# Two expert stages: tokens turned by VectorE in 32x32 blocks that pass through DRAM

### What is the reference?

```python
x = x + _L0_attn_a_ref(_layernorm(x), ...)      # stage a
x = x + _L0_ffn_ref(_layernorm(x), ...)         # expert stage f1
x = x + _L0_attn_b_ref(_layernorm(x), ...)      # stage b
x = x + _L0_ffn_ref(_layernorm(x), ...)         # expert stage f2, same weights

def _L0_ffn_ref(hidden_states, gate_w, Wg, Wu, Wd, Ws_g, Ws_u, Ws_d):   # b, s, d = 8, 1024, 256
    cap = int(s * F_C / e)                                              # 128, e = 16 experts, 512 wide
    scores = jax.nn.softmax(jnp.einsum('bsd,ed->bse', hidden_states, gate_w), axis=-1).transpose(0, 2, 1)
    topk_w, topk_idx = jax.lax.top_k(scores, cap)
    x_tok = jnp.take_along_axis(hidden_states[:, None, :, :], topk_idx[..., None], axis=2)
    g = jnp.einsum('becd,efd->becf', x_tok, Wg)
    u = jnp.einsum('becd,efd->becf', x_tok, Wu)
    h = jax.nn.gelu(g, approximate=False) * u
    eo = jnp.einsum('becf,edf->becd', h, Wd) * topk_w[..., None]
    out = zeros.at[flat_idx].add(eo)                                    # scatter-add by token
    shared = (gelu(hidden_states @ Ws_g.T) * (hidden_states @ Ws_u.T)) @ Ws_d.T
    return out + shared
```

### What does the change do?

PE's transposes and the banks f_bank_t go. DVE turns each 32x32 block of a group's tokens in place (two transposes of 128x512 into blocks_t), at the start of the step before the one that uses them; SP stores blocks_t in DRAM (token_blocks) and reads it back by four DMAs, each of which fills 32 partitions of `lined` with blocks in their right places; ACT and DVE make the high and low parts from `lined`, at the same place in their order as before. The token loads of the shared groups and the gathers of the routed groups are issued one group earlier. At the start of a stage the loads stand ahead of the first store and placing, and the loads of expert 0's weights come behind the store and placing of group 1.

```diff
+        blocks_t = sb("blocks_t", [P, TH * D])
+        lined = sb("lined", [P, NB, KD, P])
...
-        t_bank = [bank(f"t{n}") for n in range(2)]
+        choice_bank = bank("choice")
...
+        def by_block(k):
+            return lined[:, :, k, :].rearrange("p b (t c) -> p b t c", c=SQ)
+        def split_of(xt, p, k):
+            return xt[:, p, k, :].rearrange("p (t b c) -> p b t c", b=NB, c=SQ)
...
+            def store_blocks(n):
+                sp.wait_ge(blocks_turned, n + 1)
+                sp.sem_inc(passed, 1)
+                sp.dma_start(blocks_out[:, :], blocks_t[:, :]).then_inc(blocks_stored, 16)
+            def place_blocks(n):
+                sp.wait_ge(blocks_stored, 16 * (n + 1))
+                sp.sem_inc(passed, 1)
+                if not (isinstance(n, int) and n == 0):
+                    for k in range(KD):
+                        sp.wait_ge(turned[k], n)
+                        sp.sem_inc(passed, 1)
+                w = KD * P
+                for a in range(NB):
+                    sp.dma_start(lined[a * SQ:(a + 1) * SQ, :, :, :].rearrange("r b k q -> r b (k q)"),
+                                 blocks_out.rearrange("(b r) (a x) -> a r b x", r=SQ, x=w)[a])\
+                        .then_inc(blocks_placed, 16)
+            def ahead(n, p, b, load=True, store_last=True, residual=True):
+                store_blocks(n + 1)
+                if load:
+                    load_tok(n + 3, 1 - p)
+                place_blocks(n + 1)
+                if store_last:
+                    store(n - 1, 1 - p, b - 1 + p)
+                if residual:
+                    load_res(n + 1, 1 - p)
...
+            store_blocks(0)
+            load_tok(2, 0)
+            place_blocks(0)
+            ahead(0, 0, 0, store_last=False, residual=False)
             expert(0)
-            with sp.Fori(1, B) as b:
+            ahead(1, 1, 0)
+            with sp.Fori(1, B - 2) as b:
                 for p in range(2):
-                    for k in range(KD):
-                        sp.wait_ge(turn_full[k], 2 * b + p - 1)
-                        sp.sem_inc(passed, 1)
-                    sp.wait_ge(tok_loaded[p], 16 * b)
-                    sp.sem_inc(passed, 1)
-                    load_tok(2 * b + p, p)
-                    store(2 * b + p - 2, p, b - 1)
-                    load_res(2 * b + p, p)
+                    ahead(2 * b + p, p, b)
+            ahead(GROUPS - 4, 0, B - 2)
             expert(1)
-            for p in range(2):
-                store(GROUPS - 2 + p, p, B - 1)
-            with sp.Fori(2, E) as e:
-                expert(e)
+            ahead(GROUPS - 3, 1, B - 2, load=False)
+            ahead(GROUPS - 2, 0, B - 1, load=False)
+            ahead(GROUPS - 1, 1, B - 1, load=False, residual=False)
+            ahead(GROUPS, 0, B, load=False, residual=False)
+            def routed_ahead(e, ps=(0, 1)):
+                for p in ps:
+                    store_blocks(GROUPS + 2 * e + p + 1)
+                    place_blocks(GROUPS + 2 * e + p + 1)
+            routed_ahead(0, (1,))
+            expert(2)
+            with sp.Fori(1, E - 2) as e:
+                routed_ahead(e)
+                expert(e + 2)
             if entry is not None:
                 entry.sp_weights(sp)
+            routed_ahead(E - 2)
+            routed_ahead(E - 1, (0,))
...
-                for k in range(KD):
-                    pool.wait_ge(turn_full[k], n - 1)
+                pool.wait_ge(blocks_turned, n - 1)
...
+            gather(GROUPS + 2, 1, 0)
             def step(q, j, prepare):
 
                 n, e, p = GROUPS + 4 * q + j, 2 * q + j // 2, j % 2
-                if prepare or j < 2:
-                    gather(n + 2, e + 1, p)
-                    if p == 0:
-                        for piece in range(PIECES // 2):
-                            piece_low(pool, e + 2, j // 2, piece)
+                if prepare or j < 1:
+                    gather(n + 3, 2 * q + (j + 3) // 2, 1 - p)
+                if (prepare or j < 2) and p == 0:
+                    for piece in range(PIECES // 2):
+                        piece_low(pool, e + 2, j // 2, piece)
...
+                act.wait_ge(blocks_placed, 16 * NB * (n + 1))
                 for k in range(KD):
-                    act.wait_ge(turn_full[k], n + 1)
-                    act.activation(xt_high[:, p, k, :], t_bank[k][:, :], ACT.Copy).then_inc(xt_high_done, 1)
+                    act.activation(split_of(xt_high, p, k), by_block(k), ACT.Copy).then_inc(xt_high_done, 1)
...
-            def turn(n, p, loaded, value):
-                pe.wait_ge(loaded[p], value)
-                for k in range(KD):
-                    pe.wait_ge(turned[k], n)
-                    for t in range(TH):
-                        ins = pe.transpose(t_bank[k][:, t * P:(t + 1) * P], tok[:, p, t, k * P:(k + 1) * P],
-                                           ident[:, :])
-                    ins.then_inc(turn_full[k], 1)
...
-                hidden(n, p, slot, 1)
-                if choice:
-                    pe.wait_ge(by_expert_done, 4)
-                if after is not None:
-                    turn(n + 1, 1 - p, *after)
-                hidden(n, p, slot, 2)
-                hidden(n, p, slot, 3)
-
-            def shared(b, p, first=False, last=False, choice=False):
-                after = (tok_gathered, 16 * TH) if last else (tok_loaded, 16 * (b + p + 1))
...
+            def turn_blocks(n, p, loaded, value):
+                dve.wait_ge(loaded[p], value)
+                if not (isinstance(n, int) and n == 0):
+                    dve.wait_ge(blocks_stored, 16 * n)
+                for k in range(KD):
+                    ins = dve.transpose(blocks_t[:, :].rearrange("p (a k t c) -> p k t a c", a=NB, k=KD, c=SQ)[:, k],
+                                        tok[:, p, :, k * P:(k + 1) * P].rearrange("p t (a r) -> p t a r", r=SQ))
+                ins.then_inc(blocks_turned, 1)
+            turn_blocks(0, 0, tok_loaded, 16)
...
-                    dve.tensor_tensor(xt_low[:, p, k, :], t_bank[k][:, :], high(xt_high[:, p, k, :]),
+                    dve.tensor_tensor(split_of(xt_low, p, k), by_block(k), high(split_of(xt_high, p, k)),
...
+                if rows is not None:
+                    turn_blocks(n + 1, 1 - p, *rows)
                 hidden(n, 0)
...
-                if turn:
+                if rows is not None:
                     token_low(n + 1, 1 - p)
...
+                rows = (tok_gathered, 16 * TH) if isinstance(b, int) and 2 * b + p == GROUPS - 1 else \
+                    (tok_loaded, 16 * (b + p + 1))
+                step(2 * b + p, p, None if first else (add_residual, b - 1 + p), rows, rounds=rounds)
...
+    token_blocks = nc.dram_tensor("token_blocks", [P, TH * D], F32).ap()
...
```

More of the change, by code:

```diff
@@ L29 @@
 EPS = 1e-5
+SQ = 32
+NB = P // SQ
 class Ring:
@@ L151, in __init__ @@
         self.share_done = sem("share_done")
-        self.scores_done = sem("scores_done")
         self.tag = tag
@@ L484, in dve_scores @@
                           self.expd[:, :, :],
-                          self.share[:, :].unsqueeze(2).to_broadcast([P, T, E]), ALU.mult)\
-            .then_inc(self.scores_done, 1)
+                          self.share[:, :].unsqueeze(2).to_broadcast([P, T, E]), ALU.mult)
 R = 64
@@ L923, in experts @@
 def experts(nc, tag, sem, x_in, xn_in, wg_t, wu_t, wd_t, sg_t, su_t, sd_t, acc, ident, scores, batch_start,
-            from_pool, const_loaded, consts, entry=None):
+            blocks_out, from_pool, const_loaded, consts, entry=None):
     with ExitStack() as ctx:
@@ L978, in experts @@
         add_set = [sem(f"add_set{n}") for n in range(2)]
-        turn_full = [sem(f"turn_full{n}") for n in range(KD)]
+        blocks_turned, blocks_stored, blocks_placed = sem("blocks_turned"), sem("blocks_stored"), sem("blocks_placed")
         turned = [sem(f"turned{n}") for n in range(KD)]
@@ L1060, in _ @@
             load_res(1, 1)
+            store_blocks(0)
+            load_tok(2, 0)
+            place_blocks(0)
+            ahead(0, 0, 0, store_last=False, residual=False)
             expert(0)
-            with sp.Fori(1, B) as b:
+            ahead(1, 1, 0)
+            with sp.Fori(1, B - 2) as b:
                 for p in range(2):
-                    for k in range(KD):
-                        sp.wait_ge(turn_full[k], 2 * b + p - 1)
-                        sp.sem_inc(passed, 1)
-                    sp.wait_ge(tok_loaded[p], 16 * b)
-                    sp.sem_inc(passed, 1)
-                    load_tok(2 * b + p, p)
-                    store(2 * b + p - 2, p, b - 1)
-                    load_res(2 * b + p, p)
-            expert(1)
-            for p in range(2):
-                store(GROUPS - 2 + p, p, B - 1)
-            with sp.Fori(2, E) as e:
-                expert(e)
+                    ahead(2 * b + p, p, b)
+            ahead(GROUPS - 4, 0, B - 2)
+            expert(1)
```

(51 more changed lines are left out.)

### What does the profiler show before the change?

How to read it: one execution, slowest core, us unless ns; L and a number is a source line. 1 busy time by engine, 2 the same in 40 slices (tenths; PEclk the granted TensorE clock), 3 DMA queues, 4 the chain that set the end, 5 groups by cost and what they waited for, 6 DMA issues and landing times. The chain is left out here.

```text
span 3321.3 us, 52699 instructions
## 1 busy us (share of the span) xinstructions
PE 3097.1 (93%) x17808; PEld 2475.7 (75%) x17808; DVE 2110.5 (64%) x3650; ACT 1376.8 (41%) x2540; POOL 1126.8 (34%) x1050
## 2 busy tenths in 40 slices
PE   7999989999999998899898898988979999999997
PEld 6778768888888887555555555555558888888886
DVE  5776657745555555878768787687747745555553
ACT  2434333334344333536445364464623334434432
POOL 1212110015777776220302303123010015767765
PEclk9999989999999999999999999999979999999999
DMA  2211132233454453314324243241332234454453
GB/s 64 76 63 38 51 115 84 87 114 88 96 114 99 96 119 74 105 59 132 88 89 126 63 133 92 79 138 58 121 114 94 84 108 90 96 118 96 96 117 45
DMA packets 246935, 309.00 MB, mean 93 GB/s; under 512 B 21056, under 2 KB 204864, under 8 KB 246848
## 3 DMA queue, kind: packets, MB, share of 16 engines
q1 hardware_dynamic: 197696, 240.72, 22.9%
q0 software_dynamic: 49152, 67.14, 11.8%
HBM read 173.57 MB, written 117.44 MB: 88 GB/s over the span
## 5 line engine op out<-in xcount | busy, mean ns | idle before, releaser
L1161 ACT ACTIVATE f_act_out<-f_bank_g 128x512 f32<-128x512 f32 x384 | 229.4, 597 | 905.6 <-PE f_bank_g L94 905.5
L1316 DVE TENSOR_TENSOR f_h<-f_bank_u,f_act_out 128x512 f32<-128x512 f32 x384 | 265.3, 691 | 381.1 <-ACT f_act_out L1161 176.4
L94 PE MATMUL f_bank_o<-f_w_high,f_h_high 128*128 128x256 f32 x1536 | 433.0, 282 | 5.9 <-DVE f_h_low L1321 5.9
L94 PE MATMUL f_bank_o<-f_w_low,f_h_high 128*128 128x256 f32 x1536 | 432.1, 281 | 0.0
L94 PE MATMUL f_bank_o<-f_w_high,f_h_low 128*128 128x256 f32 x1536 | 432.1, 281 | 0.0
L94 PE MATMUL f_bank_g<-f_xt_high,f_w_high 128*128 128x512 f32 x768 | 312.1, 406 | 14.2 <-DVE f_w_low L1012 10.9
L2145 DVE TENSOR_REDUCE b_row_shift<-b_bank_s 128x1 f32<-128x1024 f32 x256 | 310.5, 1213 | 22.9 <-PE b_bank_s L1981 21.5
L1862 ACT ACTIVATE b_prob<-b_bank_s,b_row_shift 128x1024 f32<-128x1024 f32 x256 | 284.5, 1111 | 74.5 <-DVE b_row_shift L2145 74.3
L94 PE MATMUL f_bank_g<-f_xt_high,f_w_low 128*128 128x512 f32 x768 | 301.0, 392 | 0.0
L94 PE MATMUL f_bank_g<-f_xt_low,f_w_high 128*128 128x512 f32 x768 | 300.5, 391 | 0.0
L1110 POOL DMA_INDIRECT f_tok<-xn,f_take_from x256 | 261.3, 1021 | 115.3 <-issue 59.8
(11 more groups left out here) (242 smaller groups left out, 6703.5 us busy)
## 6 DMA issues: line engine op xcount, KB each, us to landing
prob_blocks<-b_blocks_t SPq DMA_DIRECT2D x64, 512.0 KB, 2.6
f_tok<-xn SPq DMA_DIRECT2D x32, 512.0 KB, 4.5
f_raw<-in_L_ffn_Wg SPq DMA_DIRECT2D x32, 512.0 KB, 4.3
f_raw<-in_L_ffn_Wu SPq DMA_DIRECT2D x32, 512.0 KB, 5.5
f_raw<-in_L_ffn_Wd SPq DMA_DIRECT2D x32, 512.0 KB, 7.6
b_prob_t<-prob_blocks SPq DMA_DIRECT2D x128, 128.0 KB, 2.9
a_x<-in_x SPq DMA_DIRECT2D x8, 1024.0 KB, 5.6
x<-a_x SPq DMA_DIRECT2D x8, 1024.0 KB, 4.5
```

Source lines behind the costliest of these rows:

```text
L94: ins = pe.matmul(out, a(k), b(k), start=(first and n == 0), stop=(last and n == total - 1))
L1161: act.activation(act_out[:, f % 2, :], g_bank[f % 2][:, :], ACT.Gelu).then_inc(gelu_done[f % 2], 1)
L1316: dve.tensor_tensor(h[:, f % 2, :], u_bank[f % 2][:, :], act_out[:, f % 2, :], ALU.mult)\
```

### How fast was the old version?

| | before |
|---|---|
| median time | 3324.55 us |
| profiled execution: time / span | 3323.26 / 3321.3 us |
| PE, PEld (weight load) busy | 3097.1 us (93%), 2475.7 us (75%) |
| DVE, ACT, POOL busy | 2110.5, 1376.8, 1126.8 us (64%, 41%, 34%) |
| DMA moved | 309.00 MB, mean 93 GB/s |
| DVE, one of: product f_h, low part f_h_low, token part f_xt_low | 0.69, 0.71, 0.68 us |
| DVE, one of: FIND_INDEX8, MATCH_REPLACE8, MAX8 (top-k) | 1.22, 1.21, 1.22 us |
| landing after issue: token load, prob_blocks<-b_blocks_t (512 KB each), b_prob_t<-prob_blocks (128 KB) | 4.5, 2.6, 2.9 us |
| DVE waits at 1012.86 us for the output bank | 2.13 us |

### What was predicted before the run?

The prediction took PE as the limit in both expert stages. Its terms, -81 + 24 + 19 + 10, came to about -28 us, taken as -30: 3294 us, range 3264 to 3328.

### What happened to the run time?

Change in run time: +3.2%.

| | before | after |
|---|---|---|
| median time (4 executions each) | 3324.79 us | 3432.72 us (3425.95 to 3439.21) |
| ratio | 1 | 1.0324 (95% interval 1.0300 to 1.0349) |
| span of the profiled execution | 3321.3 us | 3426.2 us |
| PE busy | 3097.1 us (93%) | 3051.3 us (89%) |
| DVE busy | 2110.5 us | 2222.2 us |

The kernel is 108 us slower, while a gain of 30 us was forecast. PE's busy time fell by 46 us, and PE lost more than that by waiting.

The account below looks back on a forecast made before the run.

Parts of the forecast that it names:

- 0.86 us for each turn removed: Expert stages: removing one group's eight PE transposes saves 0.86 us, for each of 94 turns.
- the 81 us: Both expert stages: total gain from 94 turns leaving PE, at 0.86 us each.
- all the routed steps would gain: Routed steps: DVE is half idle, so its added transposes fit and the 0.86 us a turn is gained.
- a store of the same size in stage b: Stage b: the same kind of store takes 2.6 us to land; used in pricing the stage entries.
- the way to the other side: Every step: DRAM round trip, queued behind weights and token loads, comes 1.2 us late, leaving 3355 us; slower had chance 0.15.
- the prediction's own entries (24 us): Start of both expert stages: load, turn, store and placing precede conversion, costing 12 us a stage, 24 in all.
- the lost gain beside top-k (19 us): 22 shared steps with top-k rounds: DVE is nearly full, so they gain nothing; 19 of the 81 us lost.
- the later turn (10 us in the sum): After two-round steps: turn starts some 4 us later, tokens come late, perhaps 1 us at ten steps, up to 3.
- the granted clock at the 1.00: Both expert stages: PE is the limit at a granted clock of 1.00; no fall was priced.

Follow-up runs that it names:

- the three orders: The changed kernel with store ahead of the next expert's weights, turn ahead of DVE's second top-k round, first store and placing ahead of residuals and later tokens: 3293.56 us.
- the entry order: The changed kernel with group 0's store and placing issued ahead of the loads of residuals and of tokens 1 and 2: 3416.61 us.

### Why was the prediction wrong?

- The main cause of the measured outcome is that the turned tokens arrive late. They go from DVE by a store to DRAM and by the placing back, and then stand in front of gelus and products in ACT's and DVE's fixed order, so lateness beyond the slack, the time that those engines could wait without PE noticing, stops PE. ACT waits 240 us for the placing, 44 of them at the start of the two stages, and PE 65 us for the low parts of the tokens and 53 us, formerly 6, for the output's operands. With the wait alone removed beyond each stage's first group, and every transpose, store, placing and load still done, the kernel took 3296.8 us against 3432.7.
- That PE would gain 0.86 us for each turn removed was right. (The two parts that were read from the rows, 0.79 and 0.09 us, make 0.88; this changes the 81 us by 2.) The eight plain shared steps, those behind top-k, went from 17.5 to 16.6 us, and with the wait removed the routed steps went from 17.7 to 16.9 us.
- That all the routed steps would gain was the step that failed. The prediction took the time of a store of the same size in stage b, 2.6 us, as a property of the transfer, and named the queue behind the weights only as the way to the other side, in every step. It is in every second step: the store goes out 2 to 3 us after 1.5 MB of weights on the same queue, and the placing that waits for it can be issued 8.2 us after it instead of 3.4. The odd steps gained 0.8 us each and the even ones lost 1.7. The 56 middle routed steps, expected at about 0.86 us less each (48 us), cost 25 us more. With the store ahead of the weights they cost 35 us less than before, and the kernel took 3353.6 us.
- That way to the other side was priced at 3355 us by 1.2 us in each of 94 steps. This leaves out the prediction's own entries (24 us) and the lost gain beside top-k (19 us); with them the same 1.2 us gives about 3400.
- The steps beside top-k were expected to gain nothing because DVE is nearly full, and to lose about 1 us, at most 3, at ten steps from the later turn (10 us in the sum). The first half was nearly right: with the blocks turned ahead of DVE's second round the 11 steps from the second of a stage on take 192 us, as before. This is a balance: the last nine gain 0.34 us each and the first two lose 3.7 us behind the longer entry. The size of the lateness was wrong: ten steps of 21.5 us instead of 17.4, and 48 us over both stages. The cure was order alone, the same work with the turn first, and the kernel took 3377.1 us.
- The prediction left the granted clock at the 1.00 of the kernel before. It falls where PE waits: its mean in the 11 steps beside top-k is 0.95 and 0.96, where it was 1.00, an estimated 19 of their 48 us.
- The entry was expected at 12 us a stage and cost 17.5. The first store waited behind loads that nobody needed yet; with these behind it the entry cost 12.4 us more than before.
- The loads of stage b's weights, 11 transfers with a store behind them, made one step of the first expert stage 28.4 us long, where it was 19.5. The prediction did not look at them; with them behind the placing that step took 17.5 us.
- With the three orders together the kernel took 3293.6 us, 0.9% faster than before. This is the number that was forecast (3294), but of another kernel, whose orders the prediction did not ask for. The removal of the transposes was sound; the place of the new trip in two queues, SP's and DVE's, made it a loss.

By the Trainium skill, "VectorE: DVE Perf Modes", section "The three transpose paths", VectorE's transpose gives a grid of 32x32 blocks, each turned for itself, and not a full 128x128 transpose. The trace shows what that entails here: two transposes of 0.69 us each, and then a store of about 3 us and four placings, issued over 1.75 us, to bring the blocks to their places. The eight transposes on PE that they replace took 0.86 us a group.

### What carries over to other kernels?

When work leaves a full engine for a longer path, count the path's slack from the issue of its first transfer to the point in each engine's program order where its result is wanted, and do so for every kind of step: steps that share a queue with a big load, steps after extra work, and the first step. A small urgent transfer goes ahead of a large one that can wait, and the work that starts a long trip goes ahead of filler work on its engine. If the other engines still wait a little, it costs nothing while the full engine does not: outside the entries 85 us of ACT's waits were left in the kernel with the three orders, and PE waited 1.3 us for the tokens' low parts. Where PE does wait, the granted clock is to be read too: here its fall cost an estimated 19 us beside the waits themselves.

### What was not expected of the hardware?

Where PE waited, its granted clock often fell. In the kernel before it was 1.00 in all steps beside top-k. In the changed kernel it fell to the lower level eleven times in steps 1 to 11 of the two stages, each time right after a wait of PE of 1.8 to 3.2 us, and the means were 0.95 and 0.96. With the blocks turned ahead of the second round it fell four times, after waits of 1.9 and 3.2 us.

The executions of most changed kernels scatter more. The changed kernel's lie within 13.3 us, those of the kernel before beside it within 1.1. In the first set of experiments the kernel before lies within 6.4 us, the one in which nothing waits for its tokens within 6.5 and the one with the store first within 9.7, but the one with the turn first within 20 and the one with the entry order within 24. With the three orders it is 19.7, and 9.2 for the kernel before beside it, though PE waits only 1.3 us for the tokens' low parts there. The even routed steps of the changed kernel's trace vary likewise, most from 18 to 20.7 us. That landing times show in the result where the work waits for a trip would fit most of this, but is not shown; which part of the DMA system varies was not tried.
